# A cast written as tensor_tensor, and no zeroed padding rows, in a slot-attention and expert kernel

### Which function is being tuned?

```python
Pn = rmsnorm(P, input_norm_w)                      # 77 context rows
k_proj, v_proj = Pn @ Wk.T, Pn @ Wv.T
for _ in range(3):
    sn = rmsnorm(slots, slot_norm_w)
    scores = jnp.einsum('bkd,bmd->bkm', sn @ Wq.T, k_proj) * SCALE
    attn = jax.nn.softmax(scores, axis=-2)         # over the 512 slots
    attn = attn / (jnp.sum(attn, axis=-1, keepdims=True) + EPS)
    updates = jnp.einsum('bkm,bmd->bkd', attn, v_proj)
    slots = gru_cell(updates, slots, gru_wih, gru_whh, gru_bih, gru_bhh)
# then x = x + slots, a layer norm, a top-2 choice among 8 experts, and the experts
```

### What was edited?

The cast of the eight factor columns becomes a tensor_tensor instruction that takes the maximum of the factors with themselves and writes the same rounded type. The four zeroings of GpSimd go, with the semaphore that others waited on, and the value tiles and the attention operands of the value matmuls have 77 partitions.

```diff
-        vals_hi = sb("vals_hi", [P, B, GATES], f32r)
-        vals_lo = sb("vals_lo", [P, B, GATES], f32r)
+        vals_hi = sb("vals_hi", [M, B, GATES], f32r)
+        vals_lo = sb("vals_lo", [M, B, GATES], f32r)
...
-            nc.gpsimd.memset(vals_hi[:].bitcast(fp32), 0.0).then_inc(pads_zeroed, 1)
-            nc.gpsimd.memset(attn_hi.bitcast(fp32), 0.0).then_inc(pads_zeroed, 1)
...
-            nc.gpsimd.memset(vals_lo[:].bitcast(fp32), 0.0).then_inc(pads_zeroed, 1)
             variance_to_rstd(2, 0)
             body(-1, (-1) % B, -1)
-            nc.gpsimd.memset(attn_lo.bitcast(fp32), 0.0).then_inc(pads_zeroed, 1)
...
-                    nc.vector.tensor_copy(fac_hl[:, 0:NQ], fac[:]).then_inc(fac_hi, 1)
+                    nc.vector.tensor_tensor(fac_hl[:, 0:NQ], fac[:], fac[:], ALU.max).then_inc(fac_hi, 1)
...
-                    return split_mm(dst[:], vals_hi[:, b, cols_of], vals_lo[:, b, cols_of], attn_hi[:, b % 2, :],
-                                    attn_lo[:, b % 2, :], start=start)
+                    return split_mm(dst[:], vals_hi[:, b, cols_of], vals_lo[:, b, cols_of], attn_hi[0:M, b % 2, :],
+                                    attn_lo[0:M, b % 2, :], start=start)
```

More of the change, by code:

```diff
@@ L188, in slot_attention_moe_kernel @@
         in_x = [sem(f"in_x{b}") for b in range(B)]
-        pads_zeroed, ident_zeroed, ident_ready, mask_set, mask_ready, ones_ready, powers_ready = sems(
-            "pads_zeroed ident_zeroed ident_ready mask_set mask_ready ones_ready powers_ready")
+        ident_zeroed, ident_ready, mask_set, mask_ready, ones_ready, powers_ready = sems(
+            "ident_zeroed ident_ready mask_set mask_ready ones_ready powers_ready")
         selsum_ready, sel_ready, fac_set = sems("selsum_ready sel_ready fac_set")
@@ L371, in vals_high @@
                 act.wait_ge(vals_done, b + 1)
-                nc.scalar.activation(vals_hi[0:M, b, :], VALS[b][0:M, 0:GATES], ACT.Copy,
+                nc.scalar.activation(vals_hi[:, b, :], VALS[b][0:M, 0:GATES], ACT.Copy,
                                      scale=ctx_rms[:, b:b + 1]).then_inc(vals_hi_ready, 1)
@@ L423, in first_values @@
             def first_values():
-                act.wait_ge(pads_zeroed, 1)
                 vals_high(0)
@@ L447, in _ @@
             vals_high(3)
-            act.wait_ge(pads_zeroed, 2)
             act.wait_ge(bias_ready, 1)
@@ L588, in vals_low @@
             def vals_low(b):
-                if b == 0:
-                    dve.wait_ge(pads_zeroed, 3)
                 dve.wait_ge(vals_hi_ready, b + 1)
-                nc.vector.scalar_tensor_tensor(vals_lo[0:M, b, :], VALS[b][0:M, 0:GATES], ctx_rms[:, b:b + 1],
-                                               vals_hi[0:M, b, :].bitcast(fp32), ALU.mult, ALU.subtract).then_inc(vals_ready, 1)
+                nc.vector.scalar_tensor_tensor(vals_lo[:, b, :], VALS[b][0:M, 0:GATES], ctx_rms[:, b:b + 1],
+                                               vals_hi[:, b, :].bitcast(fp32), ALU.mult, ALU.subtract).then_inc(vals_ready, 1)
             def reset(s):
@@ L620, in new_slots, with weights_low @@
                                                ALU.mult, ALU.add).then_inc(h_ready, 1)
-            def weights_low(s, p, first):
+            def weights_low(s, p):
                 dve.wait_ge(attn_hi_ready, s + 1)
-                if first:
-                    dve.wait_ge(pads_zeroed, 4)
                 nc.vector.tensor_tensor(attn_lo[0:M, p, :], attn[:], attn_hi[0:M, p, :].bitcast(fp32),
@@ L682, in body @@
                 if on(0, STEPS - 1):
-                    weights_low(k, b % 2, lo == 0)
+                    weights_low(k, b % 2)
                 if lo == STEPS - 1:
```

### What does the profiler show before the change?

How to read it: one execution, slowest core, us unless ns; L and a number is a source line. 1 busy time by engine, 2 the same in 40 slices (tenths; PEclk the granted TensorE clock), 3 DMA queues, 4 the chain that set the end, 5 groups by cost and what they waited for, 6 DMA issues and landing times.

```text
span 272.7 us, 3970 instructions
## 1 busy us (share of the span) xinstructions
PE 251.3 (92%) x1180; PEld 184.4 (68%) x1180; DVE 216.1 (79%) x496; ACT 168.3 (62%) x309; POOL 111.4 (41%) x95
## 2 busy tenths in 40 slices
PE   7779999999999999999899999999989999899993
PEld 5546777876678666876656766777656776566672
DVE  4787659898898989898999998967988679764452
ACT  2436556756675656775875567657666576666661
POOL 7454135523553245302116833264423544235540
PEclk9968799999999999999999999999999999999999
DMA  6930000000000000000000000010000100001001
GB/s 184 326 101 4 0 0 1 2 0 0 1 0 0 0 0 0 2 0 0 4 0 1 0 0 4 0 38 0 4 0 0 38 0 0 0 0 40 2 0 38
DMA packets 7934, 5.39 MB, mean 20 GB/s; under 512 B 435, under 2 KB 7407, under 8 KB 7919
## 3 DMA queue, kind: packets, MB, share of 16 engines
q1 hardware_dynamic: 6687, 4.62, 5.9%
q10 hardware_dynamic: 1232, 0.59, 0.8%
HBM read 4.16 MB, written 1.05 MB: 19 GB/s over the span
## 4 chain that ended last, share of the span: by engine, by line
PE 64%; DVE 25%; issue 6%; ACT 1%; DMA 1%; POOL 0%; DVEq 0%; ACTq 0%; POOLq 0%
PE bank L934 16%; PE bank L935 13%; PE bank L936 13%; DVE fac_hl L701 5%; DVE work L917 4%; PE bank L1012 4%; PE bank L1149 3%; PE bank L1027 3%; PE bank L1045 2%; PE bank L1053 2%; DVE xn_tok L567 2%; PE bank L966 1%; DMA x_tok<-in_x_dram 1%; PE bank L1037 1%; DVE zd L615 1%
## 5 line engine op out<-in xcount | busy, mean ns | idle before, releaser
L332 POOL TENSOR_TENSOR g_lo<-work,g_hi 128x512 fp32r<-128x512 f32 x40 | 52.4, 1314 | 75.1 <-ACT g_hi L487 74.8
L917 DVE TENSOR_TENSOR work<-work,bank 128x512 f32<-128x512 f32 x64 | 43.7, 683 | 22.1 <-ACT work L512 21.2
L512 ACT ACTIVATE work<-bank 128x512 f32<-128x512 f32 x72 | 42.3, 592 | 23.7 <-PE bank L936 17.9
L487 ACT ACTIVATE g_hi<-work 128x512 fp32r<-128x512 f32 x72 | 45.3, 629 | 17.0 <-DVE work L917 16.3
L284 POOL TENSOR_TENSOR fac<-stat,powers 128x4 f32<-128x4 f32 x12 | 14.2, 1182 | 52.5 <-DVE stat L670 52.5
L934 PE MATMUL bank<-g_lo,w_hi 128*128 128x512 f32 x72 | 31.9, 443 | 0.3 <-POOL g_lo L332 0.3
L934 PE MATMUL bank<-in_lo,w_hi 128*128 128x512 f32 (+1 forms) x72 | 30.0, 417 | 1.2 <-DVE work L917 1.1
L936 PE MATMUL bank<-g_hi,w_hi 128*128 128x512 f32 x72 | 28.5, 396 | 0.0
L936 PE MATMUL bank<-in_hi,w_hi 128*128 128x512 f32 (+1 forms) x72 | 28.5, 395 | 0.0
L935 PE MATMUL bank<-in_hi,w_lo 128*128 128x512 f32 (+1 forms) x72 | 28.4, 395 | 0.0
L935 PE MATMUL bank<-g_hi,w_lo 128*128 128x512 f32 x72 | 28.4, 395 | 0.0
(11 more groups left out here) (152 smaller groups left out, 574.5 us busy)
## 6 DMA issues: line engine op xcount, KB each, us to landing
x_tok<-in_x_dram SPq DMA_DIRECT2D x4, 256.0 KB, 6.1
w_ffn<-in_L_ffn_Wu_dram SPq DMA_DIRECT2D x1, 1024.0 KB, 7.6
out_dram<-h_t SPq DMA_DIRECT2D x4, 256.0 KB, 2.3
w_ffn<-in_L_ffn_W_dram SPq DMA_DIRECT2D x2, 128.0 KB, 7.7
gru_nat<-in_L_xattn_gru_wih_dram ACTq DMA_DIRECT2D x1, 192.0 KB, 5.6
gru_nat<-in_L_xattn_gru_whh_dram ACTq DMA_DIRECT2D x1, 192.0 KB, 6.2
ctx_tok<-in_ctx_dram SPq DMA_DIRECT2D x1, 154.0 KB
wk_nat<-in_L_xattn_Wk_dram ACTq DMA_DIRECT2D x1, 64.0 KB, 2.9
```

The lines of the kernel that those rows point to most:

```text
L332: nc.gpsimd.tensor_tensor(g_lo[:, f % HLR, :], gc[:, f % GR, :], g_hi[:, f % HLR, :].bitcast(fp32), ALU.subtract).then_inc(g_lo_ready, 1)
L487: nc.scalar.activation(g_hi[:, f % HLR, :], src[:, f % GR, :], ACT.Copy).then_inc(g_hi_ready, 1)
L512: nc.scalar.activation(g[:, f % GR, :], UP[f % UPR][:], ACT.Gelu).then_inc(gelu_done, 1)
L917: nc.vector.tensor_tensor(gc[:, f % GR, :], g[:, f % GR, :], CB[e % 2][:], ALU.mult).then_inc(scaled, 1)
```

### What were the times without the change?

| | before |
|---|---|
| median of 3 runs | 274.36 us (273.94 to 275.46) |
| span of the profiled execution | 272.7 us |
| TensorE busy | 251.3 us (92%) |
| VectorE busy | 216.1 us (79%) |
| ScalarE busy | 168.3 us (62%) |
| GpSimd busy | 111.4 us (41%) |
| chain that ended last, TensorE / VectorE | 64% / 25% |
| line 701 in that chain | 5% |

### What did the forecast say?

TensorE was taken to set the pace in the steady rounds, with one hole in each while it waits for the split factors. The sum was 274.4 - 7.6 - 2.7 = 264.1 us; predicted 264.2 us, range 261.6 to 267.6.

### Did it help?

Change in run time: +8.4%.

| | before | after |
|---|---|---|
| median of 6 runs each | 274.91 us (272.72 to 279.01) | 297.38 us (296.41 to 306.34) |
| span of the profiled execution | 272.7 us | 304.6 us |
| TensorE's mean granted clock there | 0.979 | 0.846 |
| TensorE busy | 251.3 us | 288.4 us |
| VectorE / GpSimd busy | 216.1 / 111.4 us | 208.7 / 106.1 us |

The changed kernel is slower: 1.084 times the time of before, with a 95% interval of 1.077 to 1.091. The profiled execution is its longest (306.34 us, clock 0.846). The other five took 296.4 to 299.7 us with clocks of 0.870 to 0.881, so the profile shows the effect somewhat larger than the median does.

What follows compares the result with a forecast made beforehand.

Steps and rivals of the forecast that it cites:

- the contraction over 77 rows changes no matmul's time: Value (context) matmuls: 77 rows cost the same time as 128, as eight weight loads take 1.09 us with either.
- The cast as a tensor_tensor at 0.17 us: Cast opening the factors' split: not held by GpSimd as tensor_tensor, 0.17 us against 1351 ns; 7.6 us over nine rounds.
- TensorE's hole of 0.80 us in each of nine bodies: Steady rounds 0 to 8: TensorE's wait for the split factors closes, 0.80 us, some 0.85 with a small hole.
- The start, 2.7 us: Start without GpSimd's zeroing: normalising instructions and short first cast gain about 1.8 us, halving of the biases 0.9 us.
- The expert stage stays as it is: Expert stage: no change of time, so no term in the sum.
- The way to slower, at 278.2 us and with a chance of 0.01: Tensor_tensor held like the cast; 108 context matmuls 0.06 us dearer each, 6.5 us against 2.7 gained; slower: 0.01.

### Why was the prediction wrong?

The prediction was 264.2 us (261.6 to 267.6), faster with a chance of 0.96; the changed kernel took 297.4 us against 274.9, 8.4% slower.

**The step that decided it: the contraction over 77 rows changes no matmul's time.** I took this from weight loads that take 1.09 us for eight with 77 rows as with 128. For a single matmul at full clock it holds: the value matmuls with 77 rows still record 0.39 us, and a body at full clock takes 8.78 us against 8.80. What failed is the silent step behind it, that the clock stays. In the changed kernel TensorE's granted clock is mostly at half, 1.2 GHz, from about 43.5 to 85 and from about 108 to 152 us. A body takes 14.78 us there instead of 8.80, on matmuls of 128 rows as well. In the profiled execution that cost the slot bodies 33.0 us: the first residual addition, which ends the slot bodies, starts at 150.6 us, and at 117.6 in a kernel with the same start, the same new cast and 128 rows.

The rows are the cause. With the value matmuls cut to 77 rows alone, and all else as before, the kernel took 309.5 us (300.2 to 318.8) against 275.3, with clocks of 0.81 to 0.88. With the new cast and the earlier start but 128 rows (VectorE zeroed the padding of the low halves while it had nothing else to do) it took 273.0 us (ratio to before 0.995) with a clock of 0.986 in its profile. With 96 rows and all else as before it took 294.9 us, with 112 rows 279.9 us, against 274.8. By this the zeros in rows 77 to 127, which add nothing to any result, kept the clock up. Why 77 rows alone cost some 12 us more than the whole change stays open.

TensorE's busy time does not show this. In the first slow stretch it was busy for 41.40 of 41.5 us, a larger share than the 84.39 of 90 us of the kernel before at full clock. When the clock fell, at about 43.5 us, it had just waited 0.65 us for the factors. But the kernel with the same start and 128 rows waits 0.65 us at the same place (43.51 us) and keeps its clock. The Trainium skill, page "TensorE: Matmul & The Clock Gate", section "What's actually happening", lets the gate follow how busy the engine has been recently. The runs agree only if busy is not read as the profile's busy time: the same number of matmuls over as many columns, with fewer rows, lost the clock. How the chip weighs rows stays open.

**The cast as a tensor_tensor at 0.17 us: wrong.** This was the largest term, 0.85 us in each of nine bodies, 7.6 us. Beside GpSimd's subtraction of the weights (1.42 us) it takes 1.33 to 1.36 us, and its end falls on the end of that subtraction. With the cast changed alone it has a median of 1.345 us over 13, and that kernel took 273.0 to 279.2 us, where 267 would have been due. I had inferred that a tensor_tensor is not held from one that ran at 0.67 us beside GpSimd's reciprocal roots. That was the wrong neighbour: the roots read four columns, the subtraction reads two wide tiles. A row of the kernel before could have told. In the expert stage an addition of two tiles, 256 columns, took 1.45 us beside a GpSimd subtraction, where the other three of its kind took 0.42 to 0.43 us:

```profile
159.01 1.29 POOL L332 TENSOR_TENSOR g_lo<-work,g_hi 128x512 fp32r<-128x512 f32 x1 [0.19 <-ACT g_hi L487]
159.13 1.45 DVE L786 TENSOR_TENSOR ahead<-tie,gt 128x256 f32<-128x256 f32 x1
```

The Trainium skill, page "SBUF — State Buffer", section "Who interferes with whom", says it: a VectorE instruction with two inputs in SBUF contends with a GpSimd instruction that reads SBUF. The trace agrees for the subtractions; for the reciprocal roots, which read SBUF too, it shows no hold (0.67 us).

**TensorE's hole of 0.80 us in each of nine bodies: the size is seen once, the number was eight.** In the changed kernel one body of the steady rounds had the new cast at 0.17 us and the full clock, as the clock had just come back. There the transpose followed the last value matmul by 0.23 us (86.07 to 86.30), where it follows by 1.03 us (94.08 to 95.11) when the cast is held. That is the 0.80 us forecast. No run closes the hole in every body, so what that is worth for the kernel is not shown. And the sum counted one body too many: in the first of the nine, in the kernel before, the cast took 1.01 us, and TensorE's transpose at 37.48 us followed without a wait. Eight bodies make 6.8 us, not 7.6.

**The start, 2.7 us: the sum fits the profile, partly by luck.** In the kernel with the new cast, 128 rows and no GpSimd zeroing beside VectorE, the first residual addition came at 117.6 instead of 120.4 us, 2.8 us sooner. The normalising instructions went from 2.98 to 1.10 us, which brought 1.6 us on TensorE, near the 1.8 forecast, though the first cast, which was to help, stayed at 1.23 us. The halving of the biases went from 1.40 to 0.50 us but brought only 0.5 us, not 0.9. The rest, 0.6 us, had no term: TensorE's clock, at half after the start in both kernels, was back at 20 us instead of after 22. Over all runs the gain is less sure: the medians are 2.3 us apart (273.0 and 275.3), but the ratio of 0.995 has an interval of 0.991 to 1.000.

**The expert stage stays as it is: right within 2 us.** From the first residual addition to the end it is 152.3 us before and 154.0 after, and the end of the last half-clock stretch lies in the latter.

**The way to slower, at 278.2 us and with a chance of 0.01,** had both the held instruction, which came true, and dearer value matmuls in it, but it priced the rows by the matmul (0.06 us each, for 108), where they act through the clock on every matmul of the slot bodies.

### What carries over to other kernels?

Before making a contraction shorter, ask what it may do to the clock of the stretch: zero rows beside real ones cost no time on TensorE here, and leaving them out cost 8%. After any change of TensorE's work, read the granted clock by stretch before the busy times: at half clock the engine looked busier (41.40 of 41.5 us), not idler. When an instruction is as long as its neighbour on GpSimd, look for a row in which the same form meets the same kind of neighbour before counting on another form to escape it.

### What did the runs show of the hardware?

- The granted clock falls with the number of contracted rows, at the same number of matmuls and columns: 0.98 with 128 rows, 0.97 with 112, 0.90 with 96 and 0.85 with 77 in the profiled executions. Over all runs the clocks of 96 rows (0.863 to 0.932) and of 77 (0.814 to 0.878) overlap.
- Where it falls the time also becomes uncertain: four runs with 77 rows alone spread over 18.6 us, six of the changed kernel over 9.9, thirteen of the kernel before over 6.2 us.
- A tensor_tensor of eight columns with both inputs in SBUF is held for 1.2 us by a wide GpSimd subtraction (1.33 to 1.36 us, free 0.17), just as the cast is (1.35 us, free 0.17); beside GpSimd's power of four columns a tensor_tensor of 512 columns is not held (0.67 us).
- GpSimd's zeroing holds a tensor_scalar of VectorE: 2.98 us for four beside it, 1.10 without.
